# Layer 0's radial numbers as float32 rows straight from the input, in place of bfloat16 parts kept in memory

**Trace summary.** One profiled execution on the slowest core, in us unless ns is written; L12 is line 12 of the kernel. 1 busy time (PEld: TensorE's weight loads), 2 busy tenths in 40 slices (PEclk: granted clock), 3 DMA queues, 4 the chain that ended last, 5 costly groups with the idle time before them and its releaser, 6 DMA issues. The chain is left out here.

```text
span 3941.3 us, 75658 instructions
## 1 busy us (share of the span) xinstructions
PE 3419.7 (87%) x17658; PEld 2317.1 (59%) x17659; DVE 2629.9 (67%) x5036; ACT 608.9 (15%) x1826; POOL 2881.0 (73%) x3029
## 2 busy tenths in 40 slices
PE   4888788888888888888777999999999999999998
PEld 3555555555555555555554666666666666666665
DVE  4666666676676666666657776666666666666665
ACT  1121122121221221221123000000000000000000
POOL 4777777777777777777746777777777777777775
PEclk7889998998899898898887999999999999999998
DMA  9555555555555555554534333333333333333333
GB/s 287 165 168 167 164 134 137 135 140 132 135 137 135 136 136 133 134 135 131 133 89 110 102 97 93 97 94 97 97 94 98 94 97 97 93 97 97 93 96 86
DMA packets 437470, 482.31 MB, mean 122 GB/s; under 512 B 138352, under 2 KB 360624, under 8 KB 437168
## 3 DMA queue, kind: packets, MB, share of 16 engines
q0 software_dynamic: 145376, 249.86, 27.1%
q1 hardware_dynamic: 172640, 141.04, 11.8%
q10 hardware_dynamic: 119408, 90.96, 7.6%
HBM read 367.20 MB, written 114.37 MB: 122 GB/s over the span
## 5 line engine op out<-in xcount | busy, mean ns | idle before, releaser
L590 POOL DMA_INDIRECT gathered<-src_table,edge_src x1563 | 1488.3, 952 | 514.8 <-issue 465.0
L590 POOL DMA_INDIRECT gathered<-x_table,edge_src x1451 | 1385.7, 955 | 501.0 <-issue 441.7
L704 PE MATMUL window<-product,spread 128*128 128x320 f32 x3150 | 1053.2, 494 | 214.3 <-DVE slab L1024 206.4
L704 PEld LDWEIGHTS window<-product,spread 128*128 128x128 f32 x3150 | 678.6, 219 | 533.2 <-issue 349.1
L764 PE MATMUL fetch_bank_even<-row_parts,match 128*128 128x480 bf16 x2695 | 564.1, 366 | 0.4
L764 PE MATMUL fetch_bank_odd<-row_parts,match 128*128 128x480 bf16 x2695 | 563.7, 366 | 0.0
L704 PE MATMUL window<-gathered,spread 128*128 128x160 f32 x2924 | 450.8, 305 | 86.1 <-DMA gathered<-x_table,edge_src 47.8
L704 PEld LDWEIGHTS window<-gathered,spread 128*128 128x128 f32 x2924 | 417.9, 192 | 149.2 <-issue 121.7
L686 PE MATMUL w_banks<-fc,hidden 64*128 64x192 f32 x3136 | 393.5, 352 | 128.7 <-DVE spread L1003 115.4
L986 DVE TENSOR_TENSOR product<-w_banks,gathered 128x192 f32<-128x192 f32 x1568 | 486.6, 345 | 0.0
L981 DVE TENSOR_TENSOR product<-w_banks,gathered 128x256 f32<-128x256 f32 (+1 forms) x896 | 340.8, 380 | 210.6 <-DMA gathered<-src_table,edge_src 135.8
(11 more groups left out here) (157 smaller groups left out, 2070.2 us busy)
## 6 DMA issues: line engine op xcount, KB each, us to landing
slab<-total SPq DMA_DIRECT2D x452, 80.0 KB, 1.9
total<-slab SPq DMA_DIRECT2D x450, 80.0 KB
sums<-total SPq DMA_DIRECT2D x98, 320.0 KB
radial<-radial_parts ACTq DMA_DIRECT2D x224, 128.0 KB
radial_parts<-parts ACTq DMA_DIRECT2D x165, 168.0 KB
gathered<-src_table,edge_src POOLq DMA_INDIRECT x1563
gathered<-x_table,edge_src POOLq DMA_INDIRECT x1451
total<-zeros ACTq DMA_DIRECT2D x55, 320.0 KB, 6.9
```

The costliest lines, as they stand in the source:

```text
L590: pool.indirect_dma_start(place, None, table, bass.IndirectOffsetOnAxis(keep["src"][0:rows, t:t + 1], axis=0),).then_inc(rows_in[h], 16)
L704: mm = pe.matmul(window[:, 0:width], spread[:, h % 2, k, :], row, start=(k == 0), stop=row is rows[-1][1])
```

**Timings so far.**

| what | before |
|---|---|
| time, median of 3 runs | 3937.33 us (3936.46 to 3941.08) |
| the profiled execution: its time, its span | 3943.14 us, 3941.3 us |
| busy share of the span: PE, DVE, ACT, POOL | 87%, 67%, 15%, 73% |
| moved by DMA | 482.31 MB, 122 GB/s |
| stores of the radial parts (`radial_parts<-parts`) | 165 of 168.0 KB |
| loads of them for the product (`radial<-radial_parts`) | 224 of 128.0 KB |
| ScalarE's idle time before silu that the split (DVE, L116) ended, 300 to 2100 us | 568.5 us |

**Task.**

```python
# layer 0, per edge; RAD, HID = 8, 64
h = silu(edge_scalars @ fcW1 / sqrt(RAD))            # (E, 8) @ (8, 64): the part that changes
w = h @ fcW2 / sqrt(HID)                             # (E, 192)
wA, wB, wC, wD = w[:, :64], w[:, 64:128], w[:, 128:160], w[:, 160:192]
xs, xv = f_s[edge_src], f_v[edge_src]                # gathered rows of the source nodes
outA = wA * xs * y0
outD = wD * einsum('eud,ed->eu', xv, y1) / sqrt(3)
outB = wB[:, :, None] * xs[:, :, None] * y1[:, None, :]
outC = wC[:, :, None] * xv * y0[:, :, None]
agg = segment_sum(concat(outA, outD, outB, outC), edge_dst)
# node maps, cos/sin of an angle, residual and layernorm; then layer 1: gather, sum, map, layernorm
```

**Patch.** The radial numbers are no longer split, stored and read back. ScalarE's queue loads 8 rows per half of a chunk from the float32 input, 16 rows in all, and TensorE multiplies them with a float32 `fc1` of 16 rows that is loaded as it lies in the input. The split of `fc1`, its masks, the waits on stored parts and the table of parts are gone. `angles` and `away` are now allocated in layer 0 alone.

```diff
-def split_in_three(nc, dve, value, rest, parts):
-
-    nc.vector.tensor_copy(parts[:, 0, :], value)
-    dve.drain()
...
-def store_parts(eng, keep, i, b, parts, stored):
...
 def load_and_embed(nc, io, keep):
...
-            for i in range(2):
-                sp.dma_start(raw[:, i * SUB:(i + 1) * SUB], io["radial"][i]).then_inc(raw_in, 16)
+            for half in range(2):
+                sp.dma_start(keep["fc1"][half * RAD:(half + 1) * RAD, :],
+                             io["fc1_rows"][half * K_HALF:half * K_HALF + RAD, :]).then_inc(weights_in, 16)
...
-                if b == SPLIT_AFTER:
-                    sp.wait_ge(split, 1)
-                    for i in range(2):
-                        for part in range(3):
-                            store_parts(sp, keep, i, part, parts[:, :, i * SUB:(i + 1) * SUB], parts_stored)
...
-            sp.wait_ge(parts_stored, 32 * 3)
...
-            dve.wait_ge(raw_in, 32)
-            split_in_three(nc, dve, raw[:], rest[:], parts).then_inc(split, 1)
...
-            split_in_three(nc, dve, fc1_rows[:], fc1_rest[:], fc1_parts)
-            dve.drain()
-            nc.vector.tensor_scalar(fc1_rows[:], fc1_parts[:, 0, :], fc1_masks[:, 0:1], None, ALU.mult)
-            dve.drain()
-            nc.vector.scalar_tensor_tensor(fc1_rows[:], fc1_parts[:, 1, :], fc1_masks[:, 1:2], fc1_rows[:],
-                                           ALU.mult, ALU.add)
-            dve.drain()
-            nc.vector.scalar_tensor_tensor(keep["fc1"][:], fc1_parts[:, 2, :], fc1_masks[:, 2:3], fc1_rows[:],
-                                           ALU.mult, ALU.add)
...
 def sum_over_edges(nc, io, keep, layer, result=None):
...
-            radial = sb("radial", [2 * K_HALF, 2, SPAN], BF16)
-            raw = sb("raw", [P, SUB])
-            rest = sb("rest", [P, SUB])
-            parts = sb("parts", [P, 3, SUB], BF16)
+            radial = sb("radial", [2 * RAD, 2, SPAN])
...
             def load_radial(i, h):
 
                 i, h = i + h // RING, h % RING
-                if h == 0 and not isinstance(i, int):
-                    act.wait_ge(parts_stored, i * 48)
-
-                at = i * (len(PAIRS) * RAD * STEP_EDGES) + h * CHUNK
-                rows = keep["radial_parts"][bass.ds(at, K_HALF * STEP_EDGES)].rearrange("(k e) -> k e", e=STEP_EDGES)
+                rows = io["radial"].rearrange("l p j -> (l p j)")[
+                    bass.ds(i * (RAD * STEP_EDGES) + h * CHUNK, RAD * STEP_EDGES)].rearrange("(k e) -> k e", e=STEP_EDGES)
                 act.dma_start(radial[:, h % 2, :],
                               rows[:, 0:2 * SPAN].rearrange("k (b e) -> b k e", b=2)).then_inc(radial_in[h % 2], 16)
...
             def loop_step(i):
 
-                act.dma_start(raw[:], io["radial"].rearrange("l p j -> p l j")[:, bass.ds(i + 2, 1), :].rearrange(
-                    "p l j -> p (l j)")).then_inc(raw_in, 16)
                 for h in range(1, RING + 1):
                     activate(i * RING + h, i, h)
...
-                    if h == 2:
-                        act.wait_ge(split, i + 1)
-                    if h >= 2:
-                        store_parts(act, keep, i + 2, h - 2, parts[:], parts_stored)
...
-            act.wait_ge(parts_stored, 48 * LOOPS)
...
                 sum_windows(c, h)
-                if weighted and h == 0 and not is_last(c, RING):
-
-                    dve.wait_ge(raw_in, i * 16 + 16)
-                    dve.wait_ge(parts_stored, i * 48 + 48)
-                    split_in_three(nc, dve, raw[:], rest[:], parts).then_inc(split, 1)
...
-            "fc1": sb("fc1", [2 * K_HALF, 2 * HID], BF16),
+            "fc1": sb("fc1", [2 * RAD, 2 * HID]),
```

More of the change, by code:

```diff
@@ L65 @@
 XT_GROUPS = BATCHES // GROUP_BATCHES
-SPLIT_AFTER = 4
+RANGES_AFTER = 4
 assert NG * G == NT and BATCHES * QUADS == NT - 1 and XT_GROUPS * GROUP_BATCHES == BATCHES
@@ L103 @@
 PI_IN = 3.1415925
-def split_in_three(nc, dve, value, rest, parts):
-    nc.vector.tensor_copy(parts[:, 0, :], value)
-    dve.drain()
-    nc.vector.tensor_tensor(rest, value, parts[:, 0, :], ALU.subtract)
-    dve.drain()
-    nc.vector.tensor_copy(parts[:, 1, :], rest)
-    dve.drain()
-    nc.vector.tensor_tensor(rest, rest, parts[:, 1, :], ALU.subtract)
-    dve.drain()
-    return nc.vector.tensor_copy(parts[:, 2, :], rest)
-def store_parts(eng, keep, i, b, parts, stored):
-    eng.dma_start(keep["radial_parts"].rearrange("(l a p j) -> l p a j", a=3, p=P, j=SUB)[
-        bass.ds(i * 3 + b, 1)].rearrange("l p a j -> (l p) a j"), parts).then_inc(stored, 16)
 def load_and_embed(nc, io, keep):
@@ L143, in load_and_embed @@
         warm = sb("warm", [P, 1])
[L144 to L150, removed]
         range_rows = sb("range_rows", [NCH // 2, 2, 2], I32)
@@ L179, in load_and_embed @@
         src_in = sem("src_in")
-        raw_in = sem("first_raw_in")
-        split = sem("first_split")
-        parts_stored = sem("first_parts_stored")
         block = ctx.enter_context(nc.Block())
-        weights = (("fc1_rows", fc1_rows), ("fc1_masks", fc1_masks), ("fc2", keep["fc2"]),
+        weights = (("fc2", keep["fc2"]),
                    ("window_nodes", keep["window_nodes"]), ("identity", keep["identity"]),
@@ L335, in take_back @@
                 scaled(keep["sc"][:, four, P:D], vector_bank(b)[:, :, 1, :], four, QUADS, MUL1).then_inc(back_out, 1)
-            for b in range(SPLIT_AFTER):
+            for b in range(RANGES_AFTER):
                 take_back(b)
-            dve.wait_ge(raw_in, 32)
-            split_in_three(nc, dve, raw[:], rest[:], parts).then_inc(split, 1)
-            for b in range(SPLIT_AFTER, SPLIT_AFTER + 3):
+            for b in range(RANGES_AFTER, RANGES_AFTER + 3):
                 take_back(b)
@@ L360, in _ @@
             nc.vector.tensor_copy(keep["ready"][:], least[:, at, 0:LOOPS])
-            take_back(SPLIT_AFTER + 3)
+            take_back(RANGES_AFTER + 3)
             dve.wait_ge(dst_in, 16)
             nc.vector.tensor_copy(keep["dst"][:], dst_int[:])
-            for b in range(SPLIT_AFTER + 4, BATCHES):
+            for b in range(RANGES_AFTER + 4, BATCHES):
                 take_back(b)
-            dve.wait_ge(weights_in, 16 * len(weights))
+            dve.wait_ge(weights_in, 16 * (len(weights) + 2))
             nc.vector.tensor_scalar(keep["fc2"][:], keep["fc2"][:], float(1 / np.sqrt(HID)), None, ALU.mult)
-            split_in_three(nc, dve, fc1_rows[:], fc1_rest[:], fc1_parts)
-            dve.drain()
-            nc.vector.tensor_scalar(fc1_rows[:], fc1_parts[:, 0, :], fc1_masks[:, 0:1], None, ALU.mult)
-            dve.drain()
-            nc.vector.scalar_tensor_tensor(fc1_rows[:], fc1_parts[:, 1, :], fc1_masks[:, 1:2], fc1_rows[:],
-                                           ALU.mult, ALU.add)
-            dve.drain()
-            nc.vector.scalar_tensor_tensor(keep["fc1"][:], fc1_parts[:, 2, :], fc1_masks[:, 2:3], fc1_rows[:],
-                                           ALU.mult, ALU.add)
             nc.vector.tensor_tensor(keep["map0"][:], keep["map0"][:],
@@ L428, in sum_over_edges @@
         norm = sb("norm", [P, 4])
-        angles = sb("angles", [P, 14])
-        away = sb("away", [P, D])
         window = psum("window", [P, 512])
@@ L435, in sum_over_edges @@
             product = sb("product", [P, 2, CH, PROD])
-            radial = sb("radial", [2 * K_HALF, 2, SPAN], BF16)
-            raw = sb("raw", [P, SUB])
-            rest = sb("rest", [P, SUB])
-            parts = sb("parts", [P, 3, SUB], BF16)
+            radial = sb("radial", [2 * RAD, 2, SPAN])
+            angles = sb("angles", [P, 14])
+            away = sb("away", [P, D])
             hidden = sb("hidden", [2 * HID, SPAN])
@@ L486, in sum_over_edges @@
         x_in = sem("x_in")
-        raw_in = sem("raw_in")
-        split = sem("split")
-        parts_stored = sem("parts_stored")
         names_made = sem("names_made")
@@ L1059, in _ @@
             if weighted:
-                dve.sem_inc(parts_stored, 48)
                 weigh(0, 0, 0)
@@ L1258, in build @@
             "early_zeros": ctx.enter_context(nc.semaphore("early_zeros")),
-            "radial_parts": nc.dram_tensor("radial_parts", ((LOOPS + 1) * len(PAIRS) * P * SUB,), BF16,
-                                           kind="Internal").ap(),
             "src_table": nc.dram_tensor("src_table", (NT * P, D), F32, kind="Internal").ap(),
```

**Forecast.** GpSimd's issue of gathers was taken to bound layer 0's loop. From 3937.3 us, 2.5 us at the start and 7 us of GpSimd waits came off, giving 3928 us, range 3916 to 3938 us.

**Outcome.** Run time stayed within half a per cent, up by 0.29%.

| | before | after |
|---|---|---|
| time, median | 3939.04 us (7 runs, 3936.46 to 3941.08) | 3950.34 us (7 runs, 3948.73 to 3952.84) |
| ratio | | 1.0029, 95% interval [1.0017, 1.004] |
| span of the profiled execution | 3941.3 us | 3949.3 us |
| moved by DMA | 482.31 MB | 424.26 MB |
| busy share: PE, VectorE, ScalarE, GpSimd | 87%, 67%, 15%, 73% | 92%, 64%, 15%, 73% |

The change makes the kernel 0.29% slower. The profiled execution of before took 3943.14 us, 4 us over its median, so the two traces show 8.0 of the 11.3 us.

What follows compares the result with a forecast made beforehand.

Steps and rivals of the forecast that it cites:

- What bounds layer 0: Layer 0's edge loop: GpSimd's issue of gathers sets the pace, 953 ns busy plus 0.30 us each, 1.25 us together.
- The gather's time as a constant: Layer 0's loop: each gather costs 953 ns busy, a figure the forecast leaves unchanged.
- GpSimd's waits for it: Layer 0's loop: GpSimd waits 18 to 20 us for VectorE; about 7 us of that was expected to vanish.
- The longer product on TensorE: Layer 0's hidden product in float32: 1.06 us, 0.65 us more per chunk, TensorE about 272 of 300 us, under the gathers' pace.
- The slower time: Layer 0's loop: longer product delays window sums and buffers, GpSimd loses 0.1 us per chunk; about 3957 us, chance of slower 0.08.
- The start: Ahead of layer 0's first gather: VectorE's 2.8 us of splitting and masking fc rows goes, taken as 2.5 us off.

Runs made afterwards that it cites:

- the edited ones: Changed kernel with one edit each: last product repeated twice or four times, bfloat16 product, old traffic back, or a compare operand in PSUM; 3915.65 to 3941.27 us.

**Why the prediction was wrong.**

The main cause, shown: after the change VectorE's compare (the instruction that marks each edge's target node among the window's 32, and reads two SBUF tiles) runs into GpSimd's gathers in nearly every chunk of layer 0 and holds them up. Layer 0 has 195 gathers over 980 ns instead of 79, and they cost 25.6 us over the usual 946 ns each, instead of 10.6 us; in layer 1 the same excess rose from 13.9 to 16.0 us. With one of the two operands of the compare moved to PSUM, and nothing else changed, 2 such gathers are left, the time falls from 3947.63 to 3915.65 us on one chip, and the change that had cost 0.29% gains 0.53% over the kernel before (0.9947 [0.9931, 0.9964]). Not all of this gain is the change's: the kernel before was not run with that operand moved, and of the 10.6 us that held gathers cost in its layer 0, its own compares cost 5.7 us.

- **What bounds layer 0: right.** The prediction took GpSimd's issue of gathers as the pace, 0.95 us busy and 0.30 us between. It is: with the held gathers gone, 241 of them fill 300 us, 1.245 us each.
- **The gather's time as a constant: wrong, and the step that failed.** The prediction took the mean gather, 953 ns, as given. It said that a shorter VectorE can give back at most GpSimd's waits for it, 18 to 20 us, and forecast 7 us of that. (The 18 us was read too high: it is 33 waits, and 0.30 us of each stands before any gather, which leaves about 8 us.) GpSimd's idle time over 0.30 us per gather fell by 11.9 us in layer 0, more than forecast. But the mean of 953 ns hides a usual 946 ns and a tail that depends on where VectorE stands: the long gathers came to 15.0 us more. So layer 0, from first to last gather, took 3.3 us longer. Layer 1, which the prediction left as it was, took 2.1 us longer, and its long gathers cost just 2.1 us more.
- **Why the gain in VectorE turned into collisions.** Before, VectorE was behind by up to 26 us and waited for slab loads (308.3 us in the loop); its place against the gathers wandered, and 45 of 223 compares began 0.3 to 0.1 us ahead of a gather, where they hold it up. After, it is early, waits for nearly every chunk's gathers (605.1 us, 212 times) and so is tied to them: 193 of 223 compares begin there. Two more products ahead of the compare, 0.6 us of useless work, took it out of the bad place, and the kernel took 3920.7 us. That waiting for the gathers is what ties the two is read from the traces; no run put VectorE behind again.
- **The longer product on TensorE: right that it does not lie on the path.** The prediction had 1.06 us for it and 272 busy us of 300; measured 1.21 us and 275.6 us. The slower time did not come the way that it feared, by buffers that come free later: GpSimd waited 0.6 us for VectorE from 300 to 2100 us. With the product in bfloat16, which leaves out the lower parts of both operands, 156 long gathers stayed and layer 0 took 7.7 us less, just the excess that went.
- **The start: wrong.** The prediction took 2.5 us off, the time of the `fc1` split on VectorE ahead of the first gather. VectorE was indeed done 2.8 us earlier, but the first gather started 2.0 us later, since SyncE's issue of the second half of `edge_y` (an input of the edges) took 4.21 us (0.80 before). The prediction looked at the engine that ended last and not at the one behind it: SyncE was done at 49.07 us before, so that, by these times, at most 1.4 us lay in VectorE alone (50.51 us). All seven traces of kernels with the float32 rows show 4.1 to 4.3 us there; why that issue is longer is not shown.
- **What stays open.** Why VectorE started behind and came up so slowly before: its first radial load ended TensorE's wait at 67.1 us (58.8 after), but with the old traffic put back alone VectorE was not behind (it waited 597.3 us for gathers) and the kernel took 3941.27 us. The split with its waits was not put back by itself. Layer 1, which no edit touched, took 1831 to 1832 us in both traces of after and 1823 to 1826 us in the edited ones. Held gathers are what differs: 129 and 120 long ones, with 16.0 and 14.5 us of excess, against 39 to 51 with 6.5 to 7.7 us. Why fewer of layer 1's VectorE instructions meet a gather in the edited kernels is not shown. Of the 32 us that the operand in PSUM won, 22 lie in layer 0 and about 7 there, so that the edit's own share is the 22.

The Trainium skill has a rule for this, in "SBUF — State Buffer", section "Who interferes with whom": a VectorE instruction with two SBUF inputs contends with a GpSimd instruction that reads SBUF, and the shared ports are an exclusive lock that whichever issues first has until it ends. The traces agree where the compare is first: the gather, which reads its row numbers from SBUF, ends as much later as the compare outlasts the point 0.135 us after the gather's start, and with one operand in PSUM no compare of layer 0 holds one. Where the compare began too late to hold the gather (0.1 to 0.05 us ahead of its start), they do not show that the gather locks VectorE out for its whole length: before and after, the compare took at most 0.52 us in place of 0.46, while the gather took 0.95 us. The same page, in "SBUF: two separate sides", warns that VectorE in a two-port mode starves the descriptors (the orders that a transfer is made of) of a DMA issued from GpSimd. The traces do not tell an instruction's mode, but three casts before and, in layer 1 after, a scaling of one tile by two numbers per partition, 39 times, held gathers too, with no second SBUF tile as input.

**What to carry to other kernels.**

Where GpSimd's queue sets the pace, its instructions' mean time isn't a constant: look for a second mode in their durations and for the VectorE instruction that runs when they start. Beside such a queue it is worth moving one operand of a VectorE instruction that reads two SBUF tiles to PSUM, where a corner of a bank that VectorE owns is free at that time. And an engine that is relieved until it only waits for another can become tied to it, so that a rare collision can become one in every turn.

**What the runs showed that was not expected.**

- An indirect gather's issue, 946 ns, was held for up to 0.22 us when a compare with both operands in SBUF was under way 0.135 us after its start. A compare that began later than about 0.1 us ahead of the gather did nothing to it, and itself took up to 0.06 us longer.
- Adding work sped the kernel up: two useless products per chunk on VectorE, 3950.34 to 3920.7 us (medians on different chips, where before differs by 0.13 us).
- The same indirect gathers in layer 1 meet the same compare (87 long ones in after, 48 with the operand moved to PSUM for layer 0 alone), so layer 1 pays for it too, and there the operand was not moved.
